# Edge loop of a graph network: the first product of a quarter is issued ahead of the sums of the quarter in front of it

## The edit

On PE `linear` of tile 0 of a quarter leaves the top of the step and is issued one step sooner, behind `linear` of tile 3 of the quarter in front and ahead of `softmax_products`. On ScalarE `square` of tile 0 is written at the end of the step before instead of at the top of its own. The semaphores and their counts stay as they are, and so does everything outside the edge loop.

```diff
@@ ScalarE, edge_functions
                     if main is None:
                         if turned is not None:
                             evacuate(turned)
+                            square(turned, 0)
                         continue
                     g, u, s = main
                     one, two = earlier(it, main, 1), earlier(it, main, 2)
-                    square(main, 0)
-                    if turned is not None:
-                        evacuate(turned)
+                    evacuate(turned)
                     square(main, 1)
...
                     square(main, 3)
+                    square(turned, 0)
@@ PE, edge_products
                     if main is not None:
-                        linear(main, 0)
                         linear(main, 1)
                     if turned is not None:
                         turn_products(turned)
...
                         linear(main, 2)
                         linear(main, 3)
+                    if turned is not None:
+                        linear(turned, 0)
+                    if main is not None:
                         softmax_products(it, main)
```

## What the kernel has to compute

```python
def _L1_gnn_ref(node_feats, src, dst, ...):
    npj = jax.nn.relu(layer_norm(node_feats @ Wp + bp, gp, betap))          # 6250 x 20
    kron = jnp.einsum('ea,ek->eak', npj[src], npj[dst]).reshape(En, -1)     # 200000 x 400
    kron = jax.nn.relu(layer_norm(kron @ Wk + bk, gk, betak))               # 200000 x 256
    kron_feat = jax.ops.segment_sum(kron, dst, num_segments=Vn)
    he = jnp.concatenate([node_feats[dst], node_feats[src]], axis=1)
    logits = jax.nn.relu(he @ We + be)
    ...                                              # softmax of the logits over the edges of each dst
    context = jax.nn.relu(jax.ops.segment_sum(hv[src] * a, dst, num_segments=Vn))
    ...                                              # GRU, concatenation, output layer, layer norms
```

## Baseline

| | before |
|---|---|
| median of 3 runs | 11439.56 us (11434.18 to 11470.89) |
| profiled execution, its own time | 11489.27 us |
| its span | 11487.8 us |
| PE busy / weight loads (PEld) | 7468.9 us (65%) / 4728.5 us (41%) |
| DVE busy | 6157.2 us (54%) |
| ScalarE (ACT) busy | 3685.2 us (32%) |
| GpSimd (POOL) busy | 4528.7 us (39%) |
| chain that ended last | issue 37%, PE 23%, another core or an unknown queue 13%, DVE 11%, ACT 7% |
| granted clock of PE, mean | 0.768 |

### Profiler output for the unedited kernel

The page is one execution under the profiler, slowest core; times in us unless marked ns, Lnnn a source line. Parts: engine busy times, 40 slices in busy tenths (PEclk is TensorE's granted clock), DMA queues, the critical chain, the costliest instruction groups (busy, mean ns, idle before and its releaser), DMA issues.

```text
span 11487.8 us, 164681 instructions
## 1 busy us (share of the span) xinstructions
PE 7468.9 (65%) x33255; PEld 4728.5 (41%) x33256; DVE 6157.2 (54%) x17346; ACT 3685.2 (32%) x10449; POOL 4528.7 (39%) x4921
## 2 busy tenths in 40 slices
PE   4145555455556999886666666666666666666798
PEld 3024344333444776332344444444344444434444
DVE  8973333333334666443555555555555555555566
ACT  0003333333332000332433333333333334333333
POOL 0006666666665000002444444444444444444300
PEclk9576777777777999555777777777777777777888
DMA  0012222222222887445555555555555555555400
GB/s 10 0 48 83 81 79 79 78 75 81 80 80 77 263 263 237 194 197 179 143 139 142 141 139 140 141 141 141 141 140 138 140 141 141 142 139 138 121 19 18
DMA packets 807300, 1398.58 MB, mean 122 GB/s; under 512 B 212678, under 2 KB 578774, under 8 KB 794075
## 3 DMA queue, kind: packets, MB, share of 16 engines
q1 hardware_dynamic: 588924, 797.11, 22.5%
q0 software_dynamic: 215360, 596.47, 18.3%
q10 hardware_dynamic: 2586, 1.37, 0.1%
HBM read 985.87 MB, written 434.45 MB: 124 GB/s over the span
## 4 chain that ended last, share of the span: by engine, by line
issue 37%; PE 23%; another core or an unknown queue 13%; DVE 11%; ACT 7%; SPq 4%; DMA 3%; DVEq 1%; ACTq 1%; POOL 0%; POOLq 0%
PE ps L1933 6%; ACT junk L974 5%; PE ps L1834 4%; SPq L530 3%; PE ps L1731 2%; DMA arena_e<-msg_dram 2%; PE ps L1849 2%; PE ps L1951 2%; DVE arena_e L1528 2%; DVE arena_r L1266 2%; PE ps L1942 1%; PE ps L1885 1%; PE ps L1980 1%; PE ps L1876 1%
## 5 line engine op out<-in xcount | busy, mean ns | idle before, releaser
L808 POOL DMA_INDIRECT arena_n<-tab_dram,idxs x2624 | 2577.6, 982 | 4466.4 <-DVE idxs L1503 1666.7
L1933 PE MATMUL ps<-arena_n 126*128 126x257 f32 x5232 | 2090.8, 518 | 1403.5 <-DVE arena_e L1528 1164.0
L1528 DVE TENSOR_TENSOR arena_e<-ps,gkx 128x257 f32<-128x257 f32 x2616 | 1082.0, 423 | 2166.1 <-ACT junk L974 1628.0
L1823 PE MATMUL ps<-arena_n,arena_r 128*128 x3520 | 1228.2, 509 | 1267.2 <-ACT arena_r L875 638.5
L787 POOL DMA_INDIRECT msg_dram<-arena_e,idxq x1760 | 1784.5, 1014 | 547.2 <-issue 536.5
L1933 PEld LDWEIGHTS ps<-arena_n 126*128 126x128 f32 x5232 | 1116.2, 248 | 1990.7 <-DVE arena_e L1528 1510.2
L974 ACT ACTIVATE junk<-ps 128x256 f32<-128x256 f32 x2616 | 997.2, 382 | 2196.2 <-remote 1090.0
L1823 PEld LDWEIGHTS ps<-arena_n,arena_r 128*128 128x128 f32 x3520 | 848.6, 253 | 1534.5 <-issue 1387.1
L880 ACT ACTIVATE arena_e<-ps,recq 128x256 f32<-128x256 f32 x1760 | 801.8, 474 | 1296.6 <-PE ps L1823 712.8
L1584 DVE SCALAR_TENSOR_TENSOR arena_e<-arena_e,rstd,nbetak_b 128x256 f32<-128x256 f32 x2608 | 1089.8, 480 | 5.7
L1731 PE MATMUL ps<-ident,arena_n 128*126 128x128 f32 (+1 forms) x3109 | 687.2, 346 | 427.4 <-issue 229.7
(11 more groups left out here) (313 smaller groups left out, 9174.5 us busy)
## 6 DMA issues: line engine op xcount, KB each, us to landing
arena_n<-m_dram SPq DMA_DIRECT2D x2624, 126.5 KB
arena_e<-msg_dram SPq DMA_DIRECT2D x441, 514.0 KB, 4.5
m_dram<-arena_e SPq DMA_DIRECT2D x49, 1413.5 KB, 4.9
m_dram<-arena_e SPq DMA_DIRECT2D x49, 1285.0 KB, 4.5
arena_n<-tab_dram,idxs POOLq DMA_INDIRECT x2624
hist_dram<-arena_r SPq DMA_DIRECT2D x163, 253.0 KB
msg_dram<-arena_e,idxq POOLq DMA_INDIRECT x1760
arena_n<-rec_dram SPq DMA_DIRECT2D x444, 8.0 KB
```

Of the source, the lines that this page charges most:

```text
L808: nc.gpsimd.indirect_dma_start(out=feat[:, u, i, :], out_offset=None, in_=tab_dram, in_offset=bass.IndirectOffsetOnAxis(ap=idxs[:, u, i:i ...
L1528: tt(hgb[:, u % 2, i, 0:HC], ps[:, bank_of(i), 0:HC], gkx[:, :], ALU.mult).then_inc(e_hg, 1)
L1823: mm(ps[:, 2 + j, 0:D], oh_t[:, q, j * P:(j + 1) * P], at(x_all, nt[u], D, MSG), start=True, stop=True).then_inc(m_x, 1)
L1933: mm(ps[:, bank_of(i), 0:HC], prods_t[0:KM, s % 2, j * P:(j + 1) * P], m_ring[0:KM, i, :], start=True, stop=True).then_inc(e_h, 1)
```

## Timing with the edit

Run time stayed within half a per cent, up by 0.17%.

| | before | with the change |
|---|---|---|
| median, 34 runs each | 11447.68 us (11414.46 to 11479.24) | 11465.46 us (11420.65 to 11512.33) |
| ratio | 1 | 1.0017, 95% interval 1.0009 to 1.0025 |
| profiled execution's span | 11487.8 us | 11478.1 us |
| mean granted clock of PE | 0.768 | 0.782 |

The change costs 0.17%, 18 us, or 0.11 us in each of 163 groups. The interval leaves out 1, so the loss is real, but it is small. A single profiled execution can't show so little: the two profiled ones stand the other way round by 10 us. What they show is how the time inside a group moved.

The account below looks back on a forecast made before the run. The prediction saw no engine full in the edge loop: a ring of three PSUM banks with two ScalarE pauses. It summed -1.2 + 0.65 us a group over 163 groups to -90 us, halved, giving about 11390 us, range 11240 to 11540 us.

Parts of the forecast that it names:

- Twice a group ScalarE pauses though PE has delivered, together a third of a group: In the edge loop, ScalarE idles 5 to 6 us twice a group after PE has delivered, about a third of it.
- Only PE's order changes: In the edge loop, ScalarE's order stays; PE's next first product moves ahead of this quarter's sums, nothing added or removed.
- Into the third quarter the square starts 1.2 us sooner, and the group gains 1.2 us if the pause starts sooner too: At the third quarter's start, the square no longer waits behind the sums: 1.2 us a group gained if the pause starts sooner.
- Into the fourth quarter it costs 0.65 us: At the fourth quarter's start, sums that ran inside the pause come after the product, delaying later work about 0.65 us.
- At the other quarters this buys little: At first, third and fourth quarter starts, little gain: the evacuation after the square still waits for the same PE work.
- The sum: Over the edge loop, -1.2 + 0.65 = -0.55 us a group, times 163, -90 us, then halved.
- the chance that the pause's end is fixed: At ScalarE's pause, it may end at a fixed time whatever comes before; the forecast halved the gain for this.
- The strongest way to the other side: the pause's end does not move with the square, 11545 us: At ScalarE's pause, only the 0.65 us loss remains, times 163, +106 us; slower by over 0.3% had chance 0.30.

## Review

### Why the prediction was wrong

I forecast 11390 us, faster by 0.4%; the kernel took 11465 us against 11448 us before, slower by 0.17%. The main cause: the gain does not reach the end of a group. A group (16 tiles, 33 us) holds two pauses of ScalarE that end close behind a set of GpSimd's gathers, and what a square gains ahead of such a pause only makes the pause longer. With the gathers left out the same change made the kernel faster by 116 us (9839.98 to 9723.53 us); with them it made it slower by 18 us.

**Twice a group ScalarE pauses though PE has delivered, together a third of a group.** Right, and the key to the case. I did not ask what the pauses were. They are not waits for work that an order of instructions can bring forward: PE's work is done, and the semaphore increment that tells of it comes late. In the kernel before 291 of 516 recorded increments of the turning products came over 0.5 us behind PE's end, 4.1 us on average, every one of them while GpSimd was issuing gathers or less than 1 us behind it. With the gathers left out not one of 595 came over 0.02 us behind, the pauses were gone (such waits of ScalarE made 8 us in all, where they made 1779), and the kernel was 1612 us shorter.

**Only PE's order changes.** Right. ScalarE's sequence of squares and evacuations in the loop is the same.

**Into the third quarter the square starts 1.2 us sooner, and the group gains 1.2 us if the pause starts sooner too.** This step failed, and it carried the forecast. The square does start sooner, but the pause then ends no sooner. In one group before, the last of 16 gathers ends at 8026.70 us and ScalarE resumes at 8026.70 us, and in one after the change it is 8030.88 and 8031.03 us. With the third quarter's product alone ahead of its sums the kernel took 11625.04 us against 11621.37 us on the same chip: no gain. Over the whole change the part of a group that holds both pauses went from 17.60 to 17.70 us. With the gathers left out it went from 8.81 to 7.60 us, of which 0.81 us lie between the third and the fourth quarter's evacuation. So about two thirds of the gain that I put there exist, and with the gathers they were not on the path.

**Into the fourth quarter it costs 0.65 us.** Right, and the size too: from the fourth quarter's evacuation, where the second pause ends, to that of the next first quarter it took 4.95 us before and 5.58 us after, 0.63 us more. With this quarter's product alone ahead of its sums the kernel lost 40 us, 0.24 us a group, so more than half of the 0.65 us comes back later in the group.

**At the other quarters this buys little.** Two terms were put at nothing here. (The sentence also names the third quarter among those that gain little, against the step above.) The first is a cost: the first product of the next first quarter now stands ahead of the context sums, which free the rows for the next set of gathers. From that quarter's evacuation to these sums it took 3.09 us before and 3.35 us after, while it took only 2.71 us where the fourth quarter's product alone was moved (on another chip). The second is what gives the loss back. From the context sums to the first gather it takes 1.95 us before and 1.74 us after, the set of 16 itself 22.86 and 22.75 us, and from its last gather to the fourth quarter's evacuation 0.20 and -0.42 us (the minus: in 63 of 150 groups ScalarE now resumes over 0.2 us before the last gather ends, in the kernel before in 26). These three return 0.94 us; the costs of 0.63 and 0.26 us make 0.89 us. All are means over 150 groups of one profiled execution each. Together the parts give -0.05 us a group, and the medians say +0.11 us; which part makes that difference the traces do not show. Why ScalarE resumes earlier against the last gather, 0.62 us and so the largest of the three, stays open.

The first of the three goes with PE's clock. The 16 instructions of the context sums took 1.94 us in a group before, by its timeline:

```profile
8002.07 1.94 PE L1951 MATMUL ps<-arena_n,ohx 128*32 128x257 f32 x16
```

and 1.05 us in a group after:

```profile
8006.92 1.05 PE L1951 MATMUL ps<-arena_n,ohx 128*32 128x257 f32 x16
```

The granted clock around them was 0.52 (mostly its level of 1.2 GHz) before and 1.00 (2.4 GHz) after. It is the third number from the end in the busy times of the stretch (its bounds, its length, busy us of PE, weight loads, DVE, ScalarE and GpSimd, PE's clock, DMA share, GB/s), here of the kernel before:

```profile
8001.00:8004.00 3.00, 3.00 (x26) 1.05 (x25) 2.35 (x7) 0.47 (x2) 0.00 (x0) 0.52 0.39 109
```

and here of the kernel after:

```profile
8006.40:8008.00 1.60, 1.60 (x26) 0.78 (x25) 1.60 (x6) 0.68 (x4) 0.00 (x0) 1.00 0.38 82
```

Such groups occur in both kernels; their number changed. The sums took under 1.3 us in 63 of 150 groups before and in 127 of 150 after, on average 1.57 and 1.14 us. It is the fourth quarter's product that does it: moved alone it gave 129 of 146 groups, the third quarter's alone 60 of 147. By what way it raises the clock was not looked into.

**The sum.** -1.2 + 0.65 us a group is -90 us, and I took half of that whole sum for the chance that the pause's end is fixed. But this chance touches only the gain: half of 1.2 us against the full 0.65 us is +0.05 us a group, +8 us, and so hardly any change. That the forecast is only 0.7% off owes as much to the small size of its terms as to the mechanism.

**The strongest way to the other side: the pause's end does not move with the square, 11545 us.** The mechanism was this one, and I gave it less weight than the gain; its time even lay above my range, which ended at 11540 us. It was 80 us too long, because only the 0.65 us was counted in it: neither the further cost at the first quarter nor what came back around the gathers.

### What to carry to other kernels

A pause in which an engine waits although its input is ready is not slack that an earlier instruction can use: find first what ends it, by looking which other engine's activity ends at that moment in many periods. An order is worth something only on the part of the ring that the slowest member leaves open; here that was the stretch from the end of one set of gathers to the sums that release the next. When work moves ahead of other work, ask of every place where this happens what the delayed work releases. A change can be tried with the suspected member left out: that tells an idea that is worth nothing from one whose worth is hidden.

### What the runs showed of the hardware that was not expected

While GpSimd issues indirect gathers of 128 rows back to back, one in 1.25 us, PE's semaphore increments come several us late (4.1 us on average for the 291 of 516 that were over 0.5 us behind in the kernel before, up to 10.7 us) and then several together, and many of SyncE's plain register instructions take about 0.7 us in place of 0.02 to 0.04 us. In a burst this begins some us behind its start (1188 of the 1195 slow instructions before stand 2 us or more behind it), and none of them stands over 1 us behind a burst's end. It held two times a group; with the gathers left out a group took 10.2 us less, of 33.0, at a PE clock of 0.96 in place of 0.77. Whether it is the number of the rows, their bytes or the issuing itself that does it was not tried, nor whether gathers spread evenly over the group would avoid it. It does not depend on the gathers alone either: with the same gathers in the changed kernel 769 of SyncE's instructions were slow in place of 1195, and no run shows why. ScalarE's table loads stand in the same place of the group, but the pauses stayed without them, and the kernel was faster by only 0.36%.
